# A whole pair's order for TensorE, units in the values' tiling, and PSUM banks dealt four and three

## What was changed

TensorE's order now comes from a string for a whole pair (8 steps): S is an st tile, c a chunk, P the values of a step, J a unit, T the turn. A pair has 32 S, 32 c, 8 P, 4 J and one T, as before; the turn of the next pair stands behind 24 of the 32 chunks and ahead of the last five st tiles. Units, products and transposes alike, are computed in four tiles of 32 output rows, as the values are; transposes become products with an identity. The chunks get four banks, and what ScalarE empties gets three. VectorE splits the maxima itself, into two pieces in float32 in place of GpSimd's three in bfloat16, so the second scores have 50 rows. The units come in another order (products of the weights first); the statistics and the normalising of the second batch's later tiles move from the opening into the first pairs, and squares of weights move into the opening. The first styles are turned by TensorE and not gathered by a DMA, and three groups of eight small matmuls are added to the end of the opening. The diff, cut to its core:

```diff
-HEAD_ROWS, MAX_ROWS = 48, 3
+HEAD_ROWS, MAX_ROWS = 48, 2
 BLOCKS = 16
 LEAD = 6
+
+
+
+ORDER = ("SJcSScJcSScScPScccSSPSccSScPcSScScPcScScSPcSSSPcScScSPcSScScPTcSScJScScJScccc")
+FIRST_UNIT = 2
...
-        MAX_BANKS, ST_BANK, ST_BANKS, PV_BANK = 3, 3, 4, 7
-        OPEN_BANK, SUM_BANK, IDLE_BANK = 4, 0, 1
+        MAX_BANKS, ST_BANK, ST_BANKS, PV_BANK = 4, 4, 3, 7
+        OPEN_BANK, SUM_BANK, IDLE_BANK, COLUMN_BANK = 4, 0, 1, 2
...
-        mpc = sb("mpc", [P, 2, 2, MAX_ROWS, TB], BF16)
+        mpc = sb("mpc", [P, 2, 2, MAX_ROWS, TB], F32)
...
-        rest = [("xt", t) for t in range(TB // 2, TB)] + [("qk", 2, m, n) for m in (Q, K) for n in range(2 * C)]
+        NORM_STEP = STEPS
+
+        rest = [("wu", i, b) for b in range(B) for i in range(2)] + [("m", b, o) for b in range(B) for o in range(HH)]
+        rest += [("xt", t) for t in range(TB // 2, TB)] + [("qk", 2, m, n) for m in (Q, K) for n in range(2 * C)]
         rest += [("v", t) for t in range(TB, NT)] + [("qk", 3, m, n) for m in (Q, K) for n in range(2 * C)]
-        rest += [("wu", i, b) for b in range(B) for i in range(2)] + [("m", b, o) for b in range(B) for o in range(HH)]
-        rest += [("skip", t) for t in range(TB)]
-        rest += [("att", t) for t in range(TB)]
-        beside = {1 + 2 * n: unit for n, unit in enumerate(rest)}
+        rest += [("skip", t) for t in range(TB)] + [("att", t) for t in range(TB)]
 
         LAG = ALL - (BLOCKS + LEAD) // 2 + 1
         banked = opening + beside_first
         OPEN = len(banked)
         banked.append(("turn", 0))
-        for v in range(ALL):
-            p, s = divmod(v, STEPS)
-            if s == TURN_AT and p + 1 < PAIRS and v < LAG:
+        step_of = {unit: (FIRST_BESIDE + n - BLOCKS - LEAD) / 2 for n, unit in enumerate(beside_first)}
+        turn_step, copy_ahead = {0: -2.0}, {}
+        n_scores, n_values, n_units = 0, -2, -FIRST_UNIT
+        for p, what in itertools.product(range(PAIRS), ORDER):
+            if n_scores == 4 * LAG:
+                break
+            if what == "S":
+                v, i = divmod(n_scores, 4)
+                banked.append(("st", v, i // 2, i % 2))
+                n_scores += 1
+            if what == "P":
+                n_values += 1
+                if n_values > 0 and n_values % STEPS == 0:
+                    copy_ahead[n_scores] = n_values // STEPS - 1
+            if what == "J":
+                if 0 <= n_units < len(rest):
+                    banked.append(rest[n_units])
+                    step_of[rest[n_units]] = n_scores / 4
+                n_units += 1
+            if what == "T" and p + 1 < PAIRS:
                 banked.append(("turn", p + 1))
-            for c, hd in ((0, 0), (0, 1), (1, 0), (1, 1)):
-                if (c, hd) == (1, 1) and v + 1 in beside:
-                    banked.append(beside[v + 1])
-                banked.append(("st", v, c, hd))
-            if s == TURN_AT and p + 1 < PAIRS and v >= LAG:
-                banked.append(("turn", p + 1))
+                turn_step[p + 1] = n_scores / 4
...
-        FREE_BANKS = (3, 4, 5, 6, 0, 1)
+        FREE_BANKS = (4, 5, 6, 3, 0, 1)
...
+            styles(0, 0, s1_spread)
             tokens(0)
-            styles(0, 0, s1_spread)
             weights(Q)
             tokens(1)
...
-            def split_max(p):
-                i = p % 2
-                own, rem = nm[:, i], nmr[:, i]
-                piece = [mpc[:, i, :, c] for c in range(MAX_ROWS)]
-                zero = zeros[:].rearrange("p (h t) -> p h t", h=2)
-                pool.wait_ge(negmax_ready, p + 1)
-                if p >= 2:
-                    pool.wait_ge(bank_filled, index[("turn", p - 2)] + 1)
-                nc.gpsimd.tensor_tensor(piece[0], own, zero, ALU.add).then_inc(msplit_own, 1)
-                pool.wait_ge(msplit_own, 4 * p + 1)
-                nc.gpsimd.tensor_tensor(rem[:, 0], own, piece[0], ALU.subtract).then_inc(msplit_own, 1)
-                pool.wait_ge(msplit_own, 4 * p + 2)
-                nc.gpsimd.tensor_tensor(piece[1], rem[:, 0], zero, ALU.add).then_inc(msplit_own, 1)
-                pool.wait_ge(msplit_own, 4 * p + 3)
-                nc.gpsimd.tensor_tensor(rem[:, 1], rem[:, 0], piece[1], ALU.subtract).then_inc(msplit_own, 1)
-                pool.wait_ge(msplit_own, 4 * p + 4)
-                nc.gpsimd.tensor_tensor(piece[2], rem[:, 1], zero, ALU.add).then_inc(negmax_split, 1)
...
+            def split_max(p, q):
+
+                i = p % 2
+                dve.wait_ge(chunk_taken, q + 1)
+                nc.vector.tensor_reduce(nm[:, i].rearrange("p h (f q) -> p h f q", f=2),
+                                        mx[:, i].rearrange("p (f k q h) -> p h f q k", f=2, k=C, h=2),
+                                        AX.X, ALU.max, negate=True).then_inc(negmax_ready, 1)
+                dve.wait_ge(negmax_ready, p + 1)
+                if p >= 2:
+                    dve.wait_ge(bank_filled, index[("turn", p - 2)] + 1)
+                nc.vector.tensor_scalar(mpc[:, i, :, HI].bitcast(I32), nm[:, i].bitcast(I32), 12, 12,
+                                        ALU.logical_shift_right, ALU.logical_shift_left).then_inc(msplit_own, 1)
+                dve.wait_ge(msplit_own, p + 1)
+                nc.vector.tensor_tensor(mpc[:, i, :, LO], nm[:, i], mpc[:, i, :, HI], ALU.subtract).then_inc(negmax_split, 1)
...
-            events += [(block_step(6) + 0.1, "stats", 2), (block_step(8) + 0.1, "stats", 3)]
-            events += [(qk_step(g, m) + 0.6, "high", (g, m)) for g in range(1, G) for m in (Q, K)]
+            events += [(1.1, "stats", 2), (3.1, "stats", 3)]
...
+            act.dma_start(cb[:, 1, 0], cond[1, 0:H].partition_broadcast(P)).then_inc(s1_spread[1], 16)
...
-            def norm_apply(k):
-                act.wait_ge(drop_ready, k - B + 1)
-                for t in range(k * TB // 2, (k + 1) * TB // 2):
-                    nc.scalar.activation(X[:, t], X[:, t], ACT.Identity, scale=rstd[:, t:t + 1],
-                                         bias=drop[:, t:t + 1]).then_inc(xhat_ready, 1)
-
+            def norm_apply(t):
+                act.wait_ge(drop_ready, 2 * t // TB - 1)
...
+                if SQUARES_AT <= n < SQUARES_AT + 4:
+                    i = n - SQUARES_AT
                     squares(i, W + i // B, i % B)
...
+            def column_product(bank, pairs, n_col=H):
+
+                for a, (left, right) in enumerate(pairs):
+                    for row in range(0, P, 32):
+                        last = nc.tensor.matmul(ps[row:row + 32, bank, 0:n_col], left[:, row:row + 32], right,
+                                                start=(a == 0), stop=(a == len(pairs) - 1), tile_position=(0, row))
+                return last
+
+            def column_turns(bank, source):
+
+                for a in range(HH):
+                    for o in range(2):
+                        col = a * H + o * P
+                        for row in range(0, P, 32):
+                            last = nc.tensor.matmul(ps[row:row + 32, bank, col:col + P], source(o, a)[:, row:row + 32], identf[:],
+                                                    start=(col == 0), stop=(col == 3 * P), tile_position=(0, row))
                 return last
...
-                    last = product(bank, [(xT[:, a, t * P:(t + 1) * P], WT[:, V, a]) for a in range(HH)])
+                    multiply = product if n < OPEN else column_product
+                    last = multiply(bank, [(xT[:, a, t * P:(t + 1) * P], WT[:, V, a]) for a in range(HH)])
...
-                    last = nc.tensor.transpose(ps[0:2 * MAX_ROWS * TB, bank].bitcast(BF16)[:, 0:P],
-                                               mpc[:, p % 2].rearrange("p h c t -> p (h c t)"), identb[:])
+                    last = nc.tensor.matmul(ps[0:2 * MAX_ROWS * TB, bank, 0:P], mpc[:, p % 2].rearrange("p h c t -> p (h c t)"),
+                                            identf[:], start=True, stop=True, tile_position=(0, 0))
...
-                if q == MAX_BANKS - 1:
-                    pe.wait_ge(second_copied, 1)
+                if q in (2, 3):
+                    pe.wait_ge(second_copied, q - 1)
...
-            for a in range(0, LAG, 2):
-                b = a + 1
-                q = 2 * (BLOCKS + LEAD) + 4 * a
-                if a % STEPS == TURN_AT and a // STEPS + 1 < PAIRS:
-                    fill(index[("st", a, 0, 0)] - 1)
-                scores(a, 0)
-                if b in beside:
-                    values_of(a - 2, (0, 1))
-                    scores(a, 1)
-                    scores(a, 2)
-                    next_chunks(q, 2)
-                    fill(index[beside[b]])
-                    next_chunks(q + 2, 1)
-                    scores(a, 3)
-                    scores(b, 0)
-                    next_chunks(q + 3, 2)
-                    scores(b, 1)
-                    values_of(a - 1, (0, 1))
-                    scores(b, 2)
-                    next_chunks(q + 5, 1)
```

(149 more changed lines are left out.)

44 lines of the change are left out of this document (6 added, 38 removed).

## The program it belongs to

```python
# x (2, 1024, 256), styles (2, 512), five weights (256, 256), all float32; 16 heads of depth d = 16
s1, s2 = styles[:, :H], styles[:, H:]
x = x * s1[:, None, :]
x = (x - mean(x)) * rsqrt(var(x) + 1e-5)                       # over the last axis
dc(w, s) = rsqrt(einsum('oi,bi->bo', w**2, s**2) + 1e-8)       # one factor for each output column
q = heads(einsum('bsh,oh->bso', x, q_weight) * dc(q_weight, s1))
k = heads(einsum('bsh,oh->bso', x, k_weight) * dc(k_weight, s1))
v_flat = einsum('bsh,oh->bso', x, v_weight) * dc(v_weight, s1) * s2
attn = softmax(einsum('bhqd,bhkd->bhqk', q, k) * d**-0.5, axis=-1)
out = einsum('bhqk,bhkd->bhqd', attn, heads(v_flat))           # heads joined again
out = einsum('bsh,oh->bso', out, w_weight) * dc(w_weight, s2)
skip = einsum('bsh,oh->bso', v_flat, u_weight) * dc(u_weight, s2)
return x_in + out + skip
```

## The kernel as it stood

| what | value |
|---|---|
| median of 3 runs | 473.81 us (471.05 to 476.65) |
| profiled execution, its own time | 470.01 us |
| its span | 467.9 us |
| TensorE matmul busy | 428.1 us (91%) |
| VectorE busy | 357.6 us (76%) |
| ScalarE busy | 330.6 us (71%) |
| GpSimd busy | 79.7 us (17%) |

### One profiled run, no edit

One profiled execution on the slowest core, in us unless ns is written; L12 is line 12 of the kernel. 1 busy time (PEld: TensorE's weight loads), 2 busy tenths in 40 slices (PEclk: granted clock), 3 DMA queues, 4 the chain that ended last, 5 costly groups with the idle time before them and its releaser, 6 DMA issues.

```text
span 467.9 us, 9274 instructions
## 1 busy us (share of the span) xinstructions
PE 428.1 (91%) x3570; PEld 218.1 (47%) x3570; DVE 357.6 (76%) x601; ACT 330.6 (71%) x664; POOL 79.7 (17%) x141
## 2 busy tenths in 40 slices
PE   4879989999999999999999999999999999999887
PEld 3635544444444444444444444444444443334345
DVE  6568897888878788889888888888887879991024
ACT  2321457798878777878789887878787778888660
POOL 6305180000602000002020203021212112000000
PEclk9998997999999999999999999999999999999899
DMA  7427916120437230303334414011030320000013
GB/s 209 129 50 279 190 43 251 35 48 9 141 125 241 105 80 10 74 8 71 148 71 162 100 23 107 19 43 41 16 91 15 94 85 25 4 13 3 18 46 101
DMA packets 22257, 38.85 MB, mean 83 GB/s; under 512 B 5546, under 2 KB 14250, under 8 KB 22214
## 3 DMA queue, kind: packets, MB, share of 16 engines
q1 hardware_dynamic: 20342, 36.95, 28.3%
q10 hardware_dynamic: 1872, 1.31, 1.1%
HBM read 19.92 MB, written 14.93 MB: 74 GB/s over the span
## 4 chain that ended last, share of the span: by engine, by line
PE 68%; DVE 10%; ACT 6%; issue 5%; DMA 4%; POOL 3%; SPq 2%; ACTq 0%; POOLq 0%
PE ps L909 22%; PE ps L859 14%; PE ps L879 14%; PE ps L787 13%; DVE mx L573 7%; ACT prob L726 3%; PE ps L918 3%; ACT ob L669 2%; DMA Wr<-in_L_cond_q_weight_dram 2%; SPq L300 1%; DMA den<-denominators 1%; DMA qst<-mT 1%; PE ps L782 1%; DMA denominators<-ob 1%; PE ps L852 1%
## 5 line engine op out<-in xcount | busy, mean ns | idle before, releaser
L573 DVE TENSOR_REDUCE mx<-ps 128x1 f32<-128x512 f32 x512 | 322.3, 684 | 61.0 <-PE ps L879 58.3
L726 ACT ACTIVATE prob<-ps 128x512 f32<-128x512 f32 x512 | 274.3, 604 | 64.0 <-PE ps L859 59.9
L879 PE MATMUL ps<-kst,qst 48*128 48x512 f32 x512 | 165.0, 445 | 6.5 <-DVE mx L573 4.8
L859 PE MATMUL ps<-qst,kst 51*128 51x512 f32 x512 | 167.0, 461 | 1.2 <-DMA qst<-mT 1.0
L909 PE MATMUL ps<-prob,vv 128*32 128x256 f32 x2048 | 141.5, 389 | 12.7 <-ACT ob L669 10.9
L879 PEld LDWEIGHTS ps<-kst,qst 48*128 48x128 f32 x512 | 74.6, 187 | 60.6 <-DVE mx L573 46.7
L859 PEld LDWEIGHTS ps<-qst,kst 51*128 51x128 f32 x512 | 71.9, 186 | 55.1 <-ACT prob L726 49.1
L909 PEld LDWEIGHTS ps<-prob,vv 128*32 128x32 f32 x2048 | 53.5, 109 | 74.9 <-ACT prob L726 24.4
L457 POOL TENSOR_TENSOR mpc<-nm,zeros 128x16 bf16<-128x16 f32 x16 | 3.5, 220 | 215.8 <-DVE nm L579 215.8
L787 PE MATMUL ps<-xT,WT 128*128 128x256 f32 (+1 forms) x112 | 34.5, 433 | 0.6 <-DVE xT L551 0.4
L787 PEld LDWEIGHTS ps<-xT,WT 128*128 128x128 f32 x112 | 19.1, 189 | 12.9 <-issue 10.3
(11 more groups left out here) (73 smaller groups left out, 225.2 us busy)
## 6 DMA issues: line engine op xcount, KB each, us to landing
qst<-q_pieces SPq DMA_DIRECT2D x30, 192.0 KB, 3.6
kst<-k_pieces SPq DMA_DIRECT2D x30, 192.0 KB, 4.4
q_pieces<-hi SPq DMA_DIRECT2D x4, 1024.0 KB, 4.1
k_pieces<-hi SPq DMA_DIRECT2D x4, 1024.0 KB, 4.9
X<-in_x_dram SPq DMA_DIRECT2D x4, 512.0 KB, 8.1
q_pieces<-lo SPq DMA_DIRECT2D x4, 512.0 KB, 5.0
k_pieces<-lo SPq DMA_DIRECT2D x4, 512.0 KB, 6.7
X<-in_x_dram SPq DMA_DIRECT2D x2, 1024.0 KB, 8.2
```

The costliest lines, as they stand in the source:

```text
L573: nc.vector.tensor_reduce(mx[:, p % 2, 2 * r + hd:2 * r + hd + 1], ps[:, q % MAX_BANKS], AX.X, ALU.max).then_inc(chunk_taken, 1)
L726: last = nc.scalar.activation(prob[:, v % 4, c, hd], ps[:, bank], ACT.Exp, scale=SCALE)
L859: last = nc.tensor.matmul(ps[:, bank], kst[rows(hd, ROWS), p % SLOTS, s * P:(s + 1) * P].bitcast(F32R), qst[rows(hd, ROWS), p % SLOTS, c * ...
L879: nc.tensor.matmul(ps[:, q % MAX_BANKS], qst[rows(hd, HEAD_ROWS), p % SLOTS, qt * P:(qt + 1) * P].bitcast(F32R), kst[rows(hd, HEAD_ROWS), ...
```

## Timing with the edit

New time over old: 0.951, so faster.

The changed kernel takes 451.06 us (median of 4 runs, 450.01 to 457.13) against 475.23 us for the kernel before, timed beside it on the same chip. The ratio is 0.951, with a 95% interval of 0.942 to 0.961: 4.9% faster, about 24 us by the medians. (One execution of either kernel ran in a slower state with a lower clock, and the ratio leaves it out.)

The account below looks back on a forecast made before the run. The prediction saw no engine at its floor, each losing time to the order in which TensorE serves the others. It took 1.1 us a pair over some 14 pairs from 473.8: 473.8 - 15.8 = 458 us, range 446 to 474.

Parts of the forecast that it names:

- The direction: Whole kernel: faster, with a chance of 0.76 for over 1%, 0.11 for within 1%.
- TensorE's turn wait: Ahead of the turn TensorE stood 0.49 us for GpSimd's split; the change removes VectorE's 1.59 us wait behind the maxima.
- The size, 1.1 us a pair: Main stretch: 1.1 us gained a pair over some 14 pairs, 15 to 16 us in all.
- VectorE's waits, taken as 3 us a pair: Between two pairs' maxima: 24.75 us, of which VectorE's work was estimated at 21.7, so about 3 us are waits.
- TensorE's 47.2 busy us of 50: Main stretch: TensorE, so busy with matmuls, can give back only part of VectorE's 3 us a pair.
- The split as a gain of its own: Behind a pair's maxima: the split is two operations, not five, helping remove the 1.59 us wait; no separate size given.
- The fourth bank: Chunk banks: a fourth carries VectorE over a block of values or a unit; no separate size given.
- The units, 3 us at most: Units in tiles of 32: about 0.06 us gained on each of 52 units, 3 us at most.
- Opening and tail unchanged, work being moved: Opening and tail: taken as unchanged, work there being moved rather than removed.
- The way to the other side: ScalarE's three banks: TensorE waits about 0.6 us at 52 units, 31 us, about 489 us; slower by over 1%: 0.13.

## Looking back

### Why the time fell by more than was forecast

The main cause: TensorE, which serves all other engines in a fixed order, stood in every pair of heads for other engines' results at fixed places, and the change took those waits away together. With three parts alone put into the kernel before, its order and units untouched (the earlier copy of the output, VectorE's split of the maxima, and four chunk banks), the kernel took 453.5 us where the kernel before, timed beside it, took 471.7: 3.5% of the whole change's 4.9%. Between the third and the fourteenth pair's maxima a pair fell from 24.72 to 22.63 us in the mean. Step by step: 23.95 us with the earlier copy alone; 23.41 with split and four banks as well; 22.99 with the rest of the change, the whole pair's order above all, but full-width units; 22.63 with the units in tiles. By the length that most pairs of the middle have, the same steps are 24.70, 23.95, 23.10, 22.45 and 22.25 us. The copy's share is the same by both; the others depend on the measure and on the order in which the parts are added.

- **The direction, and TensorE's turn wait: right.** The forecast took the wait of TensorE for the split of the maxima, ahead of the turn, as the first thing to go. In the changed kernel the turn has no idle time before it, and VectorE's wait of 1.59 us behind the maxima has shrunk to 0.2 to 0.4; one of 1.03 us is left at the pair's end.
- **The size, 1.1 us a pair: too small by half.** The forecast was 15.8 us, from 1.1 us a pair over some 14 pairs (14 times 1.1 is 15.4), and the 1.1 was worked out from no row. VectorE's waits, taken as 3 us a pair, were 4.1 (12.2 us in three pairs). Eleven ordinary pairs fell by 2.09 us each, 23.0 us in all; the first two pairs rose by 5.2 us and the last two by 2.0, so that all fifteen fell by 15.8 us. That this is the forecast's figure is luck. Two steps of the reasoning failed. First, a wait was overlooked: TensorE stood 10.9 us in 15 waits for ScalarE's copy of a finished pair's output, 0.72 us in most pairs. With that copy one exponent earlier (three in the tail) and nothing else changed, the kernel took 463.7 us against 473.5, and a pair 23.95 us. Second, TensorE's 47.2 busy us of 50 were read as a floor that leaves little to give back. That is 23.3 us a pair, and most pairs now take about 22.3. In the kernel before itself, two steps without a standing wait took TensorE 5.6 to 5.7 us, 22.4 to 22.8 us for the eight steps of a pair, and that could have been read from its timeline: the busy time, whose ends are modelled, held waits.
- **The split as a gain of its own: wrong.** The forecast counted on the shorter split to end TensorE's wait. Moved to VectorE alone, it left the pair at 24.75 us: a wait of 0.48 us stood one instruction earlier, at a chunk whose bank VectorE freed only after its split.
- **The fourth bank, which "carries VectorE over a block": right only in company.** Alone in the kernel before it gave 0.1 us a pair and nothing in time, as TensorE still stood for the copy and the turn. Undone in the changed kernel it cost 1.95 us a pair and the whole gain (477.7 us). With three banks TensorE's loads for chunks waited 13.3 us for VectorE in three pairs there, with four 5.5 us; in the kernel before, with three banks, it was 7.6 us.
- **The units, 3 us at most: right as far as the runs can tell.** Back in full width, the changed kernel's pair was 0.20 us longer (0.36 in the mean of eleven), and the time of 451.4 us showed no difference. The Trainium skill, "TensorEngine Tiling (Array Packing)", section "Tiling Modes", says that a change of the tiling mode drains TensorE. No run here prices such a change by itself.
- **Opening and tail unchanged, work being moved: right for what was moved, wrong for the tail.** Work that left the opening came back in the first two pairs, which took 5.2 us more. The statistics of later tiles, moved into the first pair, and the normalising and scaling, moved to ScalarE in and about the second, met engines with little room: VectorE filled 25.70 of 27.10 us, ScalarE 25.57 of 26.70. The kernel before with copy, split and banks, without these moves, took 49.9 us for the two pairs, the changed kernel 53.7. The opening itself seems to have grown shorter: with full-width units the changed kernel reached the first maxima at 54.9 us, with a clock of 0.95 from 20 us on, the kernel before at 59.4 with 0.96. In the profiled execution of the changed kernel that clock was 0.78, and they came at 59.2 us. That these moves are the cause is read from busy times; they were not undone alone. The tail fell by 4.7 us; 3.3 us of it came with the earlier copy alone.
- **The way to the other side, a wait of TensorE for ScalarE's ring of three banks at each unit: did not come.** In the stretch from 132 to 338 us TensorE's weight loads for st tiles waited 14.4 us for exponents, 26.8 in the kernel before, and 0.4 us at most at a time. With three banks for ScalarE put into the kernel before alone, such a wait did stand ahead of the turn, 0.76 us, in place of the 0.49 us for GpSimd.

What stays open is how the last 0.4 to 0.65 us a pair, which came with the order and what else changed with it, divides among its parts; whether split or fourth bank alone would have done beside the copy; and whether GpSimd's slower split would have been hidden behind the later turn. Three pairs of the changed kernel were still 0.9 to 1.7 us longer than the rest, and in each VectorE waited 1.5 to 2.1 us for a DMA of the softmax sums, 0.81 us or less in the kernel before; what they would take without that wait was not tried either.

### What to carry to other kernels

In a kernel where one engine serves the others in a fixed order, list every wait of that engine that recurs at one place of the period, and add them all: the wait that was overlooked, 0.72 us in most pairs, came to 10.9 us, and the one that was looked at to 6.3. Take the period without standing waits from the timeline as the floor, not the busy share. A buffer, or a faster producer, tried alone may give nothing while the next wait in the order takes over what it frees; judge parts that feed one another together, and judge work that is moved by the room of the engine that gets it. Compare the granted clock of a stretch before its times are compared.

### What was not expected of the hardware

VectorE's maxima over 512 columns are recorded with 0.68 us each, but 22 in a row took 13.84 us, 0.63 us each, so busy times added up from single rows overstate its load. And the first of the 16 shifts that split the maxima took 1.17 us where the median of the others is 0.175 us (all five kernels with that split show it: 1.17 to 1.18 us in the three with the new order, 1.60 to 1.61 us in the two with the order by hand; why is open):

```profile
L585 DVE TENSOR_SCALAR mpc<-nm x16: 174/175/1173, 59.5 to 407.4; 128x16 int32<-128x16 int32 x16
```
